# Attention rewritten: two heads of a pair in two row tiles, operands placed by DMA

## The chip, the core and the metric

The kernel runs on one core of a Trainium2 chip. The metric is the device time of one execution in microseconds; the median of three runs is given. PE is TensorE, DVE is VectorE, ACT is ScalarE, POOL is GpSimd, SP is SyncE, which here only issues DMAs.

## The reference

One decoder layer on x of 4 batches x 512 tokens x 256 features: self attention, cross attention to a context of the same size, and a mixture of eight experts. Cut to the attention, which is what the change touches (q, k, v are projections of a normalised x, in cross attention k and v of the context; 16 heads of 16 features):

```
scores = einsum('bhqd,bhkd->bhqk', q, k) / 4
scores = where(mask == 0, -1e9, scores)
attn = softmax(scores)
out = einsum('bhqk,bhkd->bhqd', attn, v)
x = x + out.reshape(b, n, d) @ W_out + b_out
```

The mask is in cross attention alone. Self attention normalises its input twice (its own layer norm behind the one of the layer).

## The kernel before

`attention` is called twice, for self (names with s_) and cross attention (x_); `experts` follows and isn't touched. A call first prepares weights (a block of its own: each weight as a high part in fp32r and a low part, the remainder), then runs a second block, in which each engine has its own program and semaphores order them.

The work is cut into 16 steps: 4 batches x 4 groups of 4 heads (g = 0 to 3), and a step into 8 units. Products are made in fp32r; to keep the precision, K and Q are held as high and low parts, so a head's 16 features take 48 rows of the contraction. In a step, for the group of that step, `scores_transposed` (L608, with the mask added by a second product in L611 for cross attention) makes keys x queries, two products a unit; ACT takes the exponentials (L727); `weighted_values` (L621) multiplies them by V, four heads in four column tiles of 32, once for each of four key tiles; V has a column of ones, so that the sums come out with the values. The maxima that the exponentials need come from `scores` (L596), queries x keys, one group ahead; DVE takes the maximum of each (L819, L822), and splits the 16 maxima of a group into two parts for the item M (L827, L829).

Everything else goes as items through two banks of PSUM, at places in the units that `items` lists: T (transposes of the normalised x and of the context), K, Q, V (projections), KD and QD (the products L556 that spread a pair's keys and queries over the rows, with a 0/1 matrix `select`; ACT copies them to KT and QT with the other head masked, L711, L714), M (maxima transposed to rows 96 to 127 of QT, L566, L716), MT (mask transposed), SUM and R (L571, L577: sums of a group transposed, inverted on 16 columns by DVE, L777, spread, transposed back, and multiplied, L782) and OUT (output projection, L586, added to x by DVE, L786). ACT reads T, K, Q, KD, QD and M; DVE reads V, MT, SUM, R and OUT; POOL makes the low parts (L448), splits the normalised result (L467, L469), places V and converts the mask. SP issues only loads of the inputs.

The order on each engine is written out by hand, with loops (Fori) over the batches; each engine takes its instructions in order. In the preparation the items of batch 0 run one after the other, the norms of the other three batches run on DVE (`norms_of`, self attention only), and the first group's scores are made between the items. At the end the last group's SUM, R and OUT run alone.

## Time and profile before

| | us |
|---|---|
| median of 3 runs | 2421.38 (2420.9 to 2422.66) |
| the profiled execution | 2431.87 |
| its span, first to last instruction | 2430.0 |
| PE busy in the span | 2090.1 (86%) |
| DVE busy | 1526.2 (63%) |
| ACT busy | 1123.2 (46%) |
| POOL busy | 651.2 (27%) |
| mean granted clock of PE | 0.930 |

The shares are means over stages with different limits. Preparation and self attention fill the span up to about 441 us, cross attention up to about 920; the experts take the rest. In rows of the trace a group gives the line, the engine, the operation, what it writes and reads, the shape, the count, then the busy time in all and the mean in ns, and then idle time before it with what ended it. Matmul durations include their pipeline, so the distance of two starts tells more of PE's pace.

### The profile page before, as it was taken

To read this page: it belongs to the slowest core of one execution; us is meant where nothing else is said; L and a number is where in the kernel's file an instruction comes from. 1 tells how busy PE (TensorE), PEld (TensorE's weight loads), DVE (VectorE), ACT (ScalarE), POOL (GpSimd) and SP (SyncE) were. 2 spreads that over 40 slices of the span, in tenths; PEclk is the share of its full clock that TensorE was granted. 3 is DMA by queue.
4 is the path that set the end of the run, shared out by engine and by line. 5 is a ranking of instruction groups with operands and counts; after the bars stand their busy time and mean duration, and the time that the engine had idled before them with its cause. 6 is when DMAs were issued, how large, how long until landed. Compare 5 with 4: busy or idle time off the path is not lost. (4 is left out here: it accounts for less than half of the span.)

```text
span 2430.0 us, 37921 instructions
## 1 busy us (share of the span) xinstructions
PE 2090.1 (86%) x12304; PEld 1641.4 (68%) x12304; DVE 1526.2 (63%) x2948; ACT 1123.2 (46%) x1606; POOL 651.2 (27%) x532
## 2 busy tenths in 40 slices
PE   2898899489999996976969694889999999999995
PEld 1565555355555545765858583778988998898895
DVE  8666665465565546585837481666776776777674
ACT  2666666246565551321212121544664664565552
POOL 3222121424133113068777762000000001001001
PEclk9999999789999996888989796999999999999997
DMA  2000000100000008075757689999998999999962
GB/s 73 1 1 0 0 0 1 56 18 27 10 17 1 0 1 225 33 247 189 262 181 264 202 302 342 422 369 356 385 389 344 384 386 353 377 386 372 357 265 70
DMA packets 142039, 465.69 MB, mean 192 GB/s; under 512 B 20803, under 2 KB 92738, under 8 KB 112656
## 3 DMA queue, kind: packets, MB, share of 16 engines
q1 hardware_dynamic: 134960, 457.68, 49.5%
q0 software_dynamic: 7008, 7.18, 1.6%
q8 instruction: 31, 0.51, 0.1%
q14 instruction: 40, 0.33, 0.0%
HBM read 379.39 MB, written 87.56 MB: 192 GB/s over the span
## 5 line engine op out<-in xcount | busy, mean ns | idle before, releaser
L1777 PE MATMUL psum<-k_w,k_basis_h 128*128 128x256 f32 (+1 forms) x3648 | 815.4, 320 | 35.4 <-DVE k_basis_l L1851 35.4
L1777 PEld LDWEIGHTS psum<-k_w,k_basis_h 128*128 128x128 f32 x3648 | 600.0, 190 | 95.8 <-DVE k_basis_l L1851 18.3
L1777 PE MATMUL psum<-k_w,k_basis_l 128*128 128x256 f32 (+1 forms) x1824 | 581.0, 319 | 0.0
L1777 PEld LDWEIGHTS psum<-k_w,k_basis_l 128*128 128x128 f32 x1824 | 345.5, 189 | 28.2
L1746 ACT ACTIVATE k_square<-k_a,marks 128x1024 f32<-128x1024 f32 x152 | 173.8, 1143 | 386.8 <-DVE k_a L1870 302.0
L1724 POOL DMA_INDIRECT out<-k_Y,k_token x38 | 66.5, 1749 | 882.7 <-DVE k_Y L1918 791.6
L1851 DVE SCALAR_TENSOR_TENSOR k_basis_l<-k_square,k_basis_h 128x1024 fp32r<-128x1024 f32 x228 | 279.4, 1226 | 7.8
L819 DVE CUSTOM_DVE_ANT_0 psum<-psum,x_mask_bias 128x512 f32<-128x512 f32 x256 | 176.3, 704 | 142.6 <-PE psum L596 111.2
L1487 ACT ACTIVATE m_hidden<-psum,m_b 128x512 f32<-128x512 f32 x128 | 88.1, 688 | 370.1 <-PE psum L1427 332.6
L1749 ACT ACTIVATE k_square<-k_square 128x1024 f32<-128x1024 f32 x228 | 242.1, 1062 | 7.2
L822 DVE TENSOR_REDUCE s_neg_max<-psum 128x1 f32<-128x512 f32 x256 | 168.2, 687 | 97.7 <-PE psum L596 97.7
L1848 DVE TENSOR_SCALAR k_basis_h<-k_square 128x1024 fp32r<-128x1024 f32 x228 | 157.7, 692 | 92.8 <-ACT k_square L1749 83.8
L1515 DVE CAST m_hid_h<-m_hidden 128x512 fp32r<-128x512 f32 x128 | 109.8, 857 | 146.8 <-ACT m_hidden L1487 145.8
L1439 PE MATMUL psum<-m_w_h,m_hid_h 128*128 128x256 f32 x512 | 152.0, 297 | 30.4 <-DVE m_hid_l L1517 20.8
L727 ACT ACTIVATE x_probsT<-psum 128x512 f32<-128x512 f32 x256 | 142.9, 598 | 63.4 <-PE psum L611 60.8
L1427 PE MATMUL psum<-hT_h,m_w_h 128*128 (+1 forms) x256 | 108.4, 423 | 64.3 <-POOL m_w_l L1400 64.3
L727 ACT ACTIVATE s_probsT<-psum 128x512 f32<-128x512 f32 x256 | 140.6, 599 | 47.2 <-PE psum L608 46.0
L1305 POOL TENSOR_TENSOR c_low<-c_raw,c_high 128x1024 fp32r<-128x1024 f32 x64 | 156.4, 2444 | 5.3
L1439 PE MATMUL psum<-m_w_l,m_hid_h 128*128 128x256 f32 x512 | 149.7, 292 | 0.0
L1439 PE MATMUL psum<-m_w_h,m_hid_l 128*128 128x256 f32 x512 | 149.6, 292 | 0.0
L1517 DVE TENSOR_TENSOR m_hid_l<-m_hidden,m_hid_h 128x512 fp32r<-128x512 f32 x128 | 138.5, 1082 | 4.4
L596 PE MATMUL psum<-x_KT,x_QT 128*128 128x512 f32 x256 | 120.9, 491 | 21.2 <-DVE x_neg_max L819 16.9
(319 smaller groups left out, 3700.9 us busy)
## 6 DMA issues: line engine op xcount, KB each, us to landing
k_w<-w_split SPq DMA_DIRECT2D x76, 2048.0 KB, 9.7
k_w<-w_split SPq DMA_DIRECT2D x152, 1024.0 KB, 8.4
c_raw<-in_kan_sl_W SPq DMA_DIRECT2D x64, 512.0 KB, 5.9
w_split<-c_high SPq DMA_DIRECT2D x64, 512.0 KB, 2.9
w_split<-c_low SPq DMA_DIRECT2D x64, 512.0 KB, 4.0
listed<-d_blank SPq DMA_DIRECT2D x1, 8712.0 KB, 28.4
k_taken<-listed SPq DMA_DIRECT2D x20, 264.0 KB, 2.8
x_mask<-in_mask SPq DMA_DIRECT2D x4, 1024.0 KB, 5.4
```

The costliest lines, as they stand in the source:

```text
L596: pe.matmul(psum[:, S_BANK + s % 2, :], QT[:, h // 2, t * P:(t + 1) * P], KT[:, h, :], start=True, stop=True).then_inc(scores_ready, 1)
L727: act.activation(probsT[:, t % 2, 2 * (u % 2) + i, :], psum[:, C_BANK + c % 3, :], ACT.Exp).then_inc(probs_ready, 1)
L819: ins = dve.tensor_tensor_reduce(out=bank, in0=bank, in1=mask_bias[:, s // 4, :], scale=-1.0, scalar=3e38, op0=ALU.add, op1=ALU.min, accum ...
L822: ins = dve.tensor_reduce(out, bank, AX_X, ALU.max, negate=True)
L1305: pool.tensor_tensor(low, raw, high.bitcast(F32), ALU.subtract).then_inc(self.low_ready, 1)
L1439: ins = pe.matmul(out, hid[:, f % 4, at], w[:, f, :],  start=(f == 0 and i == 0 and t % 2 == 0), stop=(f == FC - 1 and i == 2), skip_group ...
L1517: dve.tensor_tensor(hid_l[:, f % 4, :], hidden[:, f % 2, :], hid_h[:, f % 4, :].bitcast(F32), ALU.subtract).then_inc(hidden_ready, 1)
L1746: ins = act.activation(s, a1[:], ACT.Tanh, bias=const["grid"][:, u:u + 1])
L1749: act.activation(s, s, ACT.Square).then_inc(square_ready, 1)
L1777: ins = pe.matmul(o, x[:, r, q, at], w[:, part, q, :], start=(first and q == 0 and i == 0 and opens), stop=(last and q == 3 and i == 2), s ...
L1848: dve.tensor_scalar(basis_h[:, r], s, -1.0, None, ALU.add).then_inc(basis_high, 1)
L1851: dve.scalar_tensor_tensor(low, wide, 1.0, high.bitcast(F32), ALU.subtract, ALU.subtract).then_inc(basis_ready, 1)
```

## The change

- K, Q: no KD and QD. The base parts stay as they are (128 rows of features, high and low), and SP copies the rows of each head by DMA into KT and QT: high, low, high of K beside high, high, low of Q, 16 rows each, 6 transfers a head (`place`). The even head of a pair goes to rows 0 to 47, the odd one to rows 64 to 111, so KT has one plane a pair. `place` of a group waits for the low part of its Q and until the batch before has made all its transposed scores of that group.
- Scores: `scores` and `scores_transposed` take the two heads of a pair in two row tiles (tile positions 0 and 64). The scores are made in pairs, in three banks instead of two, and one and a half groups ahead: in units 0 to 3 the second half of the next group, in units 4 to 7 the first half of the group after that. In cross attention the mask's product now comes first for both heads.
- Maxima: M gives 8 rows (two parts of four heads); ACT copies them to `max_rows`, and SP sends them by four DMAs to rows 48, 49, 112 and 113 of QT (`send_rows`); KT has ones there. The transposed scores of a step wait for them.
- Sums: V's padding is all ones, so rows 16 to 31 of each column tile of the result hold the sum 16 times. DVE inverts the whole 128x512 tile (`invert`, unit 2 of the next step), SP copies the inverse sums by four DMAs onto the rows of the values (`shift`), and DVE multiplies (`normalise`, unit 4, waits for the shift). SUM and R go.
- One bank for the items; other places for them; normalisation of the next batch in g = 0; a tile of its own for the next V; all loops written out, waits on constants.
- Preparation: T, K and Q of the first half, V; then the norms on DVE; then the scores, with the second half of K and Q (and MT) between them; SP places all four groups and sends the first rows. The clearing of KT by DVE (L334) and the load of `select` go.

```diff
-    S_BANK, C_BANK, ITEM_BANK, O_BANK = 0, 2, 5, 7
...
+    S_BANK, C_BANK, ITEM_BANK, O_BANK = 0, 3, 6, 7
...
-        ahead, group = divmod(g + 2, HG)
-        if not (last and ahead):
-            for i, (at_k, at_q) in enumerate(((2, 3), (5, 6)) if g == 2 else ((0, 1), (2, 5))):
-                put(at_k, "KD", ahead, GP * group + i)
-                put(at_q, "QD", ahead, GP * group + i, late=(g == 2 and i == 0))
-        if not first:
-            put(2, "SUM", -1 if g == 0 else 0, (g - 1) % HG, late=True)
-            put(4, "R", -1 if g == 0 else 0, (g - 1) % HG)
-        if not (last and g == HG - 1):
-            put(7, "M", *divmod(g + 1, HG))
...
+        if cross and b + 1 < B and g == 0:
+            put(1, "T", b + 1, 0, late=True)
+            put(3, "T", b + 1, 1, late=True)
+        if b + 1 < B and g == 1:
+            put(0, "T", b + 1, SRC * KC - 2, late=True)
+            put(1, "T", b + 1, SRC * KC - 1, late=True)
+            put(3, "K", b + 1, 0)
+            put(4, "Q", b + 1, 0)
+            put(6, "V", b + 1, 0, late=True)
+            put(7, "V", b + 1, 1, late=True)
+        if b + 1 < B and g == 2:
+            put(1, "K", b + 1, 1)
+            put(2, "Q", b + 1, 1)
+        if cross and b + 1 < B and g == 3:
+            for t in range(TT - 1):
+                put(2 * t + 2, "MT", b + 1, t, late=True)
+        if cross and b > 0 and g == 0:
+            put(2, "MT", b, TT - 1, late=True)
+        if q + 1 < STEPS_:
+            put(5, "M", *divmod(q + 1, HG))
+        if b > 0 and g == 0:
+            put(6, "OUT", b - 1, 0, late=True)
+            put(7, "OUT", b - 1, 1, late=True)
...
+    first_items = [("T", 0, i) for i in range(SRC * KC)] + [("K", 0, 0), ("Q", 0, 0), ("V", 0, 0), ("V", 0, 1)]
+    between = [("K", 0, 1), ("Q", 0, 1)] + [("MT", 0, t) for t in range(TT if cross else 0)]
+    last_items = [("OUT", B - 1, 0), ("OUT", B - 1, 1)]
...
+        group, s = (q + 1, HALF + 2 * u) if u < UNITS // 2 else (q + 2, 2 * u - HALF)
+        return [(group, s), (group, s + 1)] if group < STEPS_ else []
...
-        QT = sb("QT", [P, HP, S], F32R)
+        KT, QT = sb("KT", [P, HP, S], F32R), sb("QT", [P, HP, S], F32R)
...
+        max_cols, max_rows = sb("max_cols", [P, TT, 4, 2], F32R), sb("max_rows", [8, S], F32R)
...
-        OT = sb("OT", [P, 2, S])
-        inv_sums, inv_rows = sb("inv_sums", [P, TT, 4]), sb("inv_rows", [P, TT, 4, PAD])
+        OT, inv = sb("OT", [P, 2, S]), sb("inv", [P, 2, S])
...
+                for n, at in enumerate((KT[32:64].bitcast(F32), KT[96:P].bitcast(F32), V[:])):
+                    pool.memset(at, 1.0).then_inc(cleared, 1)
...
+                def place(b, g):
+                    c = g // 2
+                    sp.wait_ge(low_ready, b * SPLITS + SPLIT_OF["Q", c] + 1)
+                    if b:
+                        sp.wait_ge(scoresT_ready, ((b - 1) * HG + g + 1) * SCORES)
+                    for head in range(4 * g, 4 * g + 4):
+                        rows = slice(HD * (head % 8), HD * (head % 8) + HD)
+                        for w, (at, parts) in enumerate(((KT, (0, 1, 0)), (QT, (0, 0, 1)))):
+                            for n, part in enumerate(parts):
+                                to = 64 * (head % 2) + HD * n
+                                sp.dma_start(at[to:to + HD, head // 2, :].bitcast(F32),
+                                             (base_h, base_l)[part][rows, c, w, :].bitcast(F32)).then_inc(placed[g], 16)
+                def send_rows(q):
+                    wait_read(sp, ("M", *divmod(q, HG)))
+                    for j in range(4):
+                        to = 64 * (j % 2) + 3 * HD
+                        sp.dma_start(QT[to:to + 2, GP * (q % HG) + j // 2, :].bitcast(F32),
+                                     max_rows[2 * j:2 * j + 2, :].bitcast(F32)).then_inc(rows_in, 16)
+                def shift(q):
+                    sp.wait_ge(inverse_step, 2 * q + 1)
+                    for j in range(4):
+                        sp.dma_start(inv[PAD * j:PAD * j + HD, q % 2, :], inv[PAD * j + HD:PAD * (j + 1), q % 2, :]
+                                     ).then_inc(shifted, 16)
...
+                for g in range(HG):
+                    place(0, g)
+                send_rows(0)
+                for q in range(STEPS_):
+                    b, g = divmod(q, HG)
+                    if g == 0 and b > 0:
+                        place(b, 3)
+                    if b + 1 < B and g >= 2:
+                        place(b + 1, g - 1)
...
+                            sp.dma_start(CTX[:], ctx_rows[b + 2]).then_inc(ctx_in, 16)
+                    if q > 0:
+                        shift(q - 1)
+                    if q + 1 < STEPS_:
+                        send_rows(q + 1)
+                    if b + 1 < B and g == 1:
+                        place(b + 1, 0)
...
-                    elif kind == "SUM":
-                        pe.wait_ge(o_out, b * HG + i + 1)
...
-                    elif kind == "R":
...
+                            ins = pe.matmul(out[0:8, t * P:(t + 1) * P], max_cols[:, t].rearrange("p j w -> p (j w)"),
+                                            ident_r, start=True, stop=True)
...
+                def scores(pair):
+                    for q, s in pair:
+                        b, g = divmod(q, HG)
+                        n, t, j = q * SCORES + s, s // 4, s % 4
+                        if s == 0:
+                            pe.wait_ge(placed[g], PLACED * (b + 1))
+                        if n >= 3:
+                            pe.wait_ge(max_ready, n - 2)
+                        at, p = slice(64 * (j % 2), 64 * (j % 2) + 3 * HD), GP * g + j // 2
+                        pe.matmul(psum[:, S_BANK + n % 3, :], QT[at, p, t * P:(t + 1) * P], KT[at, p, :],
+                                  start=True, stop=True, tile_position=(64 * (j % 2), 0)).then_inc(scores_ready, 1)
...
+                def scores_transposed(q, u):
+                    g, t, p = q % HG, u // 2, GP * (q % HG) + u % 2
+                    c = 2 * (UNITS * q + u)
+                    if u == 0:
+                        pe.wait_ge(rows_in, 64 * (q + 1))
                     if cross:
-                        ins = pe.matmul(out_c, ident_b, mask_biasT[:, t, :], start=False, stop=True)
-                    ins.then_inc(scoresT_ready, 1)
-                def weighted_values(b, g, t):
-                    pe.wait_ge(probs_ready, b * TILES + 4 * (TT * g + t) + 4)
+                        for i in range(2):
+                            if c + i >= 3:
+                                pe.wait_ge(probs_ready, c + i - 2)
+                            pe.matmul(psum[:, C_BANK + (c + i) % 3, :], ident_b, mask_biasT[:, t, :],
+                                      start=True, stop=False)
+                    for i in range(2):
+                        if not cross and c + i >= 3:
+                            pe.wait_ge(probs_ready, c + i - 2)
+                        at = slice(64 * i, 64 * i + 3 * HD + 2)
+                        pe.matmul(psum[:, C_BANK + (c + i) % 3, :], KT[at, p, t * P:(t + 1) * P], QT[at, p, :],
+                                  start=not cross, stop=True, tile_position=(64 * i, 0)).then_inc(scoresT_ready, 1)
...
+                for n in range(SCORES // 2):
+                    scores([(0, 2 * n), (0, 2 * n + 1)])
+                    if n < len(between):
+                        item_products(between[n])
+                scores([(1, 0), (1, 1)])
+                item_products(("M", 0, 0))
+                for n in range(1, HALF // 2):
+                    scores([(1, 2 * n), (1, 2 * n + 1)])
...
+                        if q:
+                            act.wait_ge(rows_in, 64 * q)
+                        act.copy(max_rows[:], src[0:8, :]).then_inc(item_read, 1)
...
+                def invert(q):
+                    dve.wait_ge(o_out, q + 1)
+                    dve.reciprocal(inv[:, q % 2, :], OT[:, q % 2, :]).then_inc(inverse_step, 1)
+                def normalise(q):
+                    o = OT[:, q % 2, :]
+                    dve.wait_ge(shifted, 64 * (q + 1))
+                    dve.tensor_tensor(o, o, inv[:, q % 2, :], ALU.mult).then_inc(inverse_step, 1)
+                if not cross:
+                    prepare_constants(dve)
+                for item in first_items:
+                    read_item(item)
+                if not cross:
+                    dve.wait_ge(x_rest_in, 16)
+                    scratch = OT[:].rearrange("p i (t d) -> p (i t) d", d=D)
+                    norms_of(dve, Count(dve, stats_step, stats_steps[0]), range(TT, NT), scratch)
+                for n in range(SCORES // 2):
+                    maximum(0, 2 * n)
+                    maximum(0, 2 * n + 1)
+                    if n < len(between):
+                        read_item(between[n])
...
+                    for u, (early, late) in enumerate(items(q)):
+                        for item in early:
+                            read_item(item)
+                        for score in scores_of(q, u):
+                            maximum(*score)
+                        if normed_tiles < LN * TT:
+                            layer_norm_tile(b + 1, normed_tiles, steps)
+                            normed_tiles += 1
+                        if u == 2 and q > 0:
+                            invert(q - 1)
+                        if u == 4 and q > 0:
+                            normalise(q - 1)
+                        for item in late:
+                            read_item(item)
+                invert(STEPS_ - 1)
+                normalise(STEPS_ - 1)
```

## Rows read from the trace of the kernel before

**Rows 1.** Busy time in two windows of 50 us, PE first, then PEld, DVE, ACT

```profile
200.00:250.00 50.00, 45.17 (x237) 28.05 (x234) 31.01 (x50) 32.17 (x57) 15.18 (x12) 0.93 0.00 0
650.00:700.00 50.00, 48.86 (x275) 28.12 (x268) 29.73 (x80) 32.81 (x59) 20.23 (x14) 1.00 0.10 32
```

**Rows 2.** Timeline of ACT: start, duration; the copies of weighted values

```profile
165.32 0.59 ACT L734 COPY s_OT<-psum 128x512 f32<-128x512 f32 x1
...
260.47 0.59 ACT L734 COPY s_OT<-psum 128x512 f32<-128x512 f32 x1
...
537.74 0.58 ACT L734 COPY x_OT<-psum 128x512 f32<-128x512 f32 x1 [0.23 <-PE psum L621]
...
644.31 0.59 ACT L734 COPY x_OT<-psum 128x512 f32<-128x512 f32 x1 [1.38 <-PE psum L621]
```

**Rows 3.** Instructions on the tile s_probsT: min/median/max ns, first and last start

```profile
L727 ACT ACTIVATE s_probsT<-psum x256: 585/597/647, 76.9 to 421.9; 128x512 f32<-128x512 f32 x128
L265 SPq DMA_DIRECT2D s_probsT<-in_w_proj x4: 338/426/455, 1.9 to 3.3; - x4
...
DMA to landing us min/median/max: 5.4/5.7/5.8
```

**Rows 4.** The same for x_probsT

```profile
L727 ACT ACTIVATE x_probsT<-psum x256: 584/597/648, 515.1 to 900.9; 128x512 f32<-128x512 f32 x128
```

**Rows 5.** Timeline of PE in self attention: start, duration

```profile
210.91 0.39 PE L541 MATMUL psum<-s_source_h,s_wk_h 128*128 128x512 f32 x1
211.14 0.39 PE L541 MATMUL psum<-s_source_l,s_wk_h 128*128 128x512 f32 x1
...
215.99 1.06 PE L621 MATMUL psum<-s_probsT,s_V 128*32 128x512 f32 x8
```

**Rows 6.** Groups by line and shape: one part of the products KD and QD

```profile
L556 PE MATMUL psum<-s_base_h,select 128*128 128x512 f32 x64 | 26.0, 407 | 2.1 <-POOL s_base_l L448 1.9 <-ACT s_QT L714 0.2
```

**Rows 7.** Groups by line and shape on DVE

```profile
L819 DVE CUSTOM_DVE_ANT_0 psum<-psum,x_mask_bias 128x512 f32<-128x512 f32 x256 | 176.3, 704 | 142.6 <-PE psum L596 111.2 <-POOL x_mask_bias L458 21.5 <-issue 7.0
L822 DVE TENSOR_REDUCE s_neg_max<-psum 128x1 f32<-128x512 f32 x256 | 168.2, 687 | 97.7 <-PE psum L596 97.7
L819 DVE DVE_READ_ACCUMULATOR2_ANT x_neg_max<- 128x1 f32 x256 | 36.3, 142 | 0.0
L777 DVE RECIPROCAL s_inv_sums<-psum 128x16 f32<-128x16 f32 x16 | 4.1, 257 | 14.4 <-PE psum L571 13.4
L1085 DVE RECIPROCAL r_inv_total<-r_total 128x4 f32<-128x4 f32 x4 | 0.7, 174 | 1.3 <-ACT r_expd L1014 1.2
L60 DVE TENSOR_TENSOR x_work<-x_inverse 128x16 f32<-128x16 f32 x3 | 0.5, 175 | 0.1
```

**Rows 8.** Timeline of SP's issues at the start

```profile
1.94 1.77 SPq L265 DMA_DIRECT2D s_probsT<-in_w_proj  x4
3.75 0.43 SPq L265 DMA_DIRECT2D s_ln_affine<-in_ln_scale  x1
```

**Rows 9.** Line 1288, transfers of 512 KB from SBUF: issue to landing

```profile
DMA to landing us min/median/max: 2.6/3.8/9.6
```

**Rows 10.** Timeline of the preparation of self attention

```profile
32.70 4.01 DVE L242 BATCH_NORM_STATS2 s_stats<-X 128x6 f32<-128x256 f32 x12
...
42.42 1.26 POOL L448 TENSOR_TENSOR s_base_l<-s_full,s_base_h 128x512 fp32r<-128x512 f32 x1 [0.45 <-ACT s_base_h L708]
...
57.05 1.29 DVE L822 TENSOR_REDUCE s_neg_max<-psum 128x1 f32<-128x512 f32 x2
```

**Rows 11.** Timeline of the end of self attention

```profile
423.68 0.58 ACT L734 COPY s_OT<-psum 128x512 f32<-128x512 f32 x1 [1.19 <-PE psum L621]
...
429.96 1.26 POOL L469 TENSOR_TENSOR s_OT_l<-s_OT,s_OT_h 128x512 fp32r<-128x512 f32 x1
```

**Rows 12.** Windows of 2 us, columns as in rows 1, the clock behind POOL

```profile
200.00:202.00 2.00, 0.23 (x4) 0.00 (x0) 1.85 (x4) 0.39 (x1) 1.26 (x1) 1.00 0.00 0
...
208.00:210.00 2.00, 2.00 (x9) 0.20 (x8) 0.00 (x0) 1.97 (x3) 0.23 (x1) 0.50 0.00 0
```

More of the change, by code:

```diff
@@ L488, in step @@
[L488 to L496 removed]
+                for item in first_items:
+                    if item[0] in ("T", "K", "Q"):
+                        low_part(item)
@@ L666, in step @@
+                for q in range(STEPS_):
+                    for u, (early, late) in enumerate(items(q)):
+                        for item in early:
+                            item_products(item)
+                        scores_transposed(q, u)
+                        scores(scores_of(q, u))
+                        if u == 1 and q > 0:
+                            weighted_values(q - 1, TT - 1)
                         if u in (3, 5, 7):
-                            weighted_values(b, g, u // 2 - 1)
@@ L749, in step @@
+                for item in first_items + between + [("M", 0, 0)]:
+                    read_item(item)
+                for q in range(STEPS_):
+                    for u, (early, late) in enumerate(items(q)):
+                        for item in early:
+                            read_item(item)
+                        exponentials(q, u)
+                        if u == 1 and q > 0:
+                            take_weighted(q - 1)
                         for item in late:
-                            read_item(item, b, n)
@@ L843, in step @@
-                def step(b, g, n, first, last):
-                    ahead, group = divmod(g + 1, HG)
-                    s = normed = 0
-                    if g == 1 and not last:
-                        steps = Count(dve, ln_step, b * NORM_STEPS)
-                    for u, (early, late) in enumerate(items(g, first, last)):
-                        if not (last and ahead):
-                            for _ in range(SCORES_IN[u]):
-                                maximum(b + ahead, group, s)
-                                s += 1
-                            if g == 1 and not last and normed < LN * TT:
-                                layer_norm_tile(b + 1, normed, steps)
-                                normed += 1
-                        for item in early + late:
-                            read_item(item, b, n)
-                            n = next_item(n)
@@ new lines, in _ @@
+                if not cross:
+                    dve.wait_ge(x_rest_in, 16)
[6 more added lines that the diff above has]
+                        read_item(between[n])
+                for s in range(HALF):
+                    maximum(1, s)
```

574 lines of the change are left out of this document (198 added, 376 removed).

## The prediction

> **What bounds the kernel now.** I read the shares by stage first, then the period of a batch, then PE's order of work, then what DVE and SP pay for one instruction. In both attention stages PE is the engine without slack: it is busy 45 of 50 us in self attention and 49 of 50 in cross attention, while DVE and ACT are busy some 30 [rows 1]. The copy of the weighted values comes once a step, so every fourth one gives the period of a batch: 260.47 - 165.32 = 95.2 us in self and 644.31 - 537.74 = 106.6 in cross attention [rows 2]. From the first to the last exponential the stages last 345 and 386 us [rows 3, 4]. All that the change can win or lose is there, in the preparation ahead of them and in the short chain behind; the experts are untouched.
>
> **The change, part by part.**
>
> *PE.* A 512-column product starts 0.23 us after the one before, and one block of weighted values (eight instructions in four column tiles) takes 1.06 [rows 5]. The 32 score products of a step so cost 7.4 us and the four blocks 4.2. If the two products of a pair run side by side in two row tiles, 16 x 0.23 = 3.7 us go. KD and QD go, 64 and 64 products in each attention [rows 6], that is 8 x 0.23 = 1.9 us a step; SUM and R go with them. So PE sheds at least 5.6 us of the 24 to 27 of a step and stops being the bound wherever another engine needs more than about 18. ACT loses the copies of KD and QD and stays below 12 (16 exponentials of 0.60 [rows 3] are 9.6).
>
> *DVE.* One maximum costs 168.2/256 = 0.66 us in self and (176.3 + 36.3)/256 = 0.83 in cross attention [rows 7], 10.5 and 13.3 a step, as before. New is a reciprocal over 128x512 in place of one over 128x16. No row shows that shape. Lower end: an ordinary pass over 512 elements, 0.69. Upper end: 512 times the whole price per element of the small one, 257/16 x 512 = 8.2 us. The two small reciprocals give a slope of (257 - 174)/12 = 6.9 ns an element, where an ordinary operation on 16 elements takes 175 in all [rows 7]; so I take 0.26 + 496 x 6.9 ns = 3.7 us. The slope agrees that it is no ordinary pass. DVE then needs in a plain step 16 maxima, two small instructions (0.35), 3.7, and a multiplication of 0.7: 15.3 in self, 18.1 in cross attention. Since the maximum queue is only three banks deep and PE runs in order, a block of weighted values between two pairs starves DVE for about 0.4 us in every second unit (four maxima 2.6, PE's loop around the block 3.0): 16.8 in self; in cross attention the two mask products and PE's loop (about 3.9 for two units) set the pace, about 19.
>
> *SP.* New on its queue are 24 placing transfers a group, four of rows and four shifts a step, 1024 in all. The four transfers from 16-row slices at the start take 3.75 - 1.94 = 1.81 us, 0.45 each [rows 8]; the cheapest of them was 0.34 [rows 3]. At 0.45 a group is a train of 10.8 us, and it stands in the queue ahead of the shift for which DVE waits at unit 4. Landing is bounded by 2.6 us, the shortest of the large transfers [rows 9], and by 5.7, that of those four [rows 3], which stood behind others; below 2.6 is possible since both ends are on chip. I take 2.6. From the reciprocal's end the shift so needs 3 x 0.45 + 2.6 = 4.0 us.
>
> Now the steps of a batch, t counted from DVE's first maximum, in self attention. Plain (g=1): reciprocal from 4.1 to 7.8, shift landed at 11.8, DVE there at 11.2, wait 0.6; with the items T, K, Q, V, which PE can only partly do under the reciprocal, about 21.8 us (before, this step is the long one too). g=3: the train may start when the step before has made its last transposed scores, at about -2.5, and frees SP at 8.3; landed at 12.3, a wait of 1.1; then 0.7 and three units of 1.5 and the tail: 19. g=2: the train of the next batch's first group is sent behind the rows of g=1, from about -7, its own train follows; SP is free at 14.6 to 16, landed at 20, and DVE, the maxima and so PE stand for 9 us: 25, and 27 since the clock drops in such a gap (below). g=0: eight normalisations and the output with its two products of 24 instructions: 26. Sum 93.8 against 95.2. The first batch has no output and no reciprocal in its first step (83.8), the last no next batch to prepare and its last 24 maxima were taken early (64.3): 335.7 against 345, -9. In cross attention, by the same steps, 24.5, 21, 27.5 and 28, 101 a batch, 91 for the first, 75 for the last: 368 against 386, -18.
>
> *Preparation.* Before, the lower part of Q is done at 43.7, the twelve other tiles' norms run on DVE from 32.7 to 57.05 and the maxima follow [rows 10]; the first exponential is at 76.9. After, DVE reads V first (about 45), so the norms end at about 67.5; the second half of K and Q is asked for only behind the first maximum, so its placing starts at about 73.5; two trains, 21.6, the rows, 4.0: the first exponential at 99 to 100, +23. The 4.9 us that DVE no longer spends on clearing KT are in that. In cross attention four trains in a row, 43 us, from the lower part of Q at about 479, and the rows behind them, give 526 to 528 against 515.1 [rows 4], +13.
>
> *Ends.* Before, from the last copy at 423.68 to the last lower part at 431.2: 7.5 us [rows 11]. After: copy 0.6, reciprocal 3.7, shift 4.0, multiplication 0.7, POOL 1.9: 10.9. Twice +3.4, +7.
>
> *At nothing.* The loops become straight code and waits on constants: PE's waits for the profile's issue are not counted as a gain. One item bank in place of two: items stand a unit or more apart, and only the preparation feels it (counted). The two clearings of 32 rows of KT take the place of one of the same size on POOL, which waits for the weights anyway. The mask and context loads keep their place on SP ahead of the shift of g=1, where no train stands.
>
> Sum: -9 - 18 + 36 + 7 = **+16 us**. The profiled execution took 2431.9 (span 2430.0), 10.5 above the median of 2421.4; so 2448 in a like profile, and 2421.4 + 16 = **2437** as the median.
>
> **The rivals.**
>
> *The trains are short (not slower).* If SP issues at the cheapest price seen, 0.34, a train is 8.2: g=2 wins 5.2 in each of six batches (31), g=0 and g=3 up to 2.6 in some seven steps (18), the preparation 2.6 for each of six to eight trains (21): 70 less, 2367. A reciprocal at 0.69 would alone win about 3 us in the twelve to fourteen steps without a train, 42: 2395; both, 2325. For it: 0.34 was measured. Against: it was the first of its row, the others were slower. It decides below about 0.42 us an issue.
>
> *Row tiles don't run side by side, or PE falls to half clock (slower still).* Each pair that runs one after the other costs 0.23, 3.7 us a step; where PE sets the pace, in 14 cross steps, 52, in self attention about half, 26: 2515. That is also the case in which the change doesn't do what it says. In the DVE-bound regime the second product of a pair waits for a maximum that the first doesn't, which pulls them apart. PE is busy 0.23 of the 2 us from 200 on, at a granted clock of 1.00 (2.4 GHz), and at 208 to 210, fully busy, it has 0.50 (1.2 GHz) [rows 12]; if the reciprocal makes such a gap in each step, about 3 us are lost in each of 28 steps, 84: 2521. By it, at an estimated 0.1 us each, a cross step would lose some 3 us and the time be about 2490. No row prices the drain by itself.
>
> *No difference that shows.* If the items hide better under the reciprocal than I count (2 us in each of six g=1 steps), 2425.
>
> **How the numbers follow.** Forecast 0.47 (mostly 2415 to 2460), short trains or a cheap reciprocal 0.30, PE still the bound 0.23. 0.2% (5 us) is about what a measurement of this kernel can tell from no change. Of the forecast 0.30 is slower by more, 0.10 within, 0.07 faster; of the second 0.27 is faster; of the third all is slower. Faster 0.34, same 0.12, slower 0.54. The upper ends of the reciprocal (4.5 us more in some 24 steps, 2545) and of the landing (3.1 more for each shift that is waited for, 28 times, 2524) I hold for unlikely, being farthest from their rows, and they lie in the same direction as the third case. The range of 2350 to 2510 takes in the short trains and most of the third case; the forecast's own is 2415 to 2460.
>
> **What would show it.** Right: a mean of the 128x512 reciprocal near 3.7; 768 placing issues near 0.45 each; DVE's multiplication waiting on a transfer, longest in g=2; first exponentials near 99 and 527; batch periods near 94 and 101; paired products starting within a few tens of ns. Wrong: a reciprocal under 1 us, trains under 9 us, DVE never waiting for a transfer, or PE as busy as before with the clock at half.

## The result, and the profile after

The changed kernel takes 2577.08 us (median of 4 runs, 2574.92 to 2586.54) beside 2421.9 of the kernel before on the same chip: a ratio of 1.0649, 95% interval 1.0621 to 1.0676, slower by 155 us. The profiled execution took 2579.13 us, its span is 2577.3 and its mean granted clock 0.841 (2430.0 and 0.930 before). The engines on the page (busy time, share, instructions):

```profile
PE 2031.9 (79%) x11506; PEld 1490.4 (58%) x11536; DVE 1559.1 (60%) x2907; ACT 992.5 (39%) x1414; POOL 652.3 (25%) x530
```

The exponentials of the two attentions (minimum, median, maximum in ns; first and last start):

```profile
L656 ACT ACTIVATE s_probsT<-psum x256: 569/597/648, 111.3 to 508.3; 128x512 f32<-128x512 f32 x128
L656 ACT ACTIVATE x_probsT<-psum x256: 591/597/648, 639.1 to 1056.9; 128x512 f32<-128x512 f32 x128
```

Windows over the two stages that these starts mark out (length, then busy time of PE, PEld, DVE, ACT and POOL, and the granted clock):

```profile
111.00:508.00 397.00, 309.32 (x1356) 134.27 (x1352) 230.09 (x340) 170.48 (x321) 69.34 (x66) 0.66 0.12 30
639.00:1057.00 418.00, 320.03 (x1661) 129.96 (x1686) 242.10 (x572) 179.61 (x334) 92.55 (x81) 0.83 0.16 39
```

Against [rows 3, 4]: self attention's preparation ends 34 us later (111.3 for 76.9) and its stage lasts 397 us for 345; cross attention's preparation, from the last exponential of self attention to its own first, takes 130.8 for 93.2, its stage 418 for 386. That is 34 + 52 + 38 + 32 = 156 us up to the last exponential of cross attention. The rest, mostly the untouched experts, takes 9 us less in this execution (1520.4 for 1529.1), so the two spans differ by 147; the medians differ by 155. PE averages 309/397 and 320/418 at clocks of 0.66 and 0.83, where it was busy 45 and 49 of 50 us in [rows 1].

The waits lead to SP. Its timeline in the step g=2 of the second batch (start, duration, line; x2 and x4 are issues in one row):

```profile
251.02 2.44 SPq L361 DMA_DIRECT2D s_QT<-s_max_rows  x4
253.56 0.54 SPq L353 DMA_DIRECT2D s_KT<-s_base_h  x1
254.13 0.59 SPq L353 DMA_DIRECT2D s_KT<-s_base_l  x1
254.77 0.58 SPq L353 DMA_DIRECT2D s_KT<-s_base_h  x1
255.39 1.22 SPq L353 DMA_DIRECT2D s_QT<-s_base_h  x2
...
268.72 0.53 SPq L353 DMA_DIRECT2D s_KT<-s_base_h  x1
...
283.20 0.59 SPq L353 DMA_DIRECT2D s_QT<-s_base_l  x1
283.83 2.48 SPq L368 DMA_DIRECT2D s_inv<-s_inv  x4
```

A placing transfer follows the one before by 0.63 us. Two trains of 24 stand behind one another, from 253.56 to 283.83, 30.3 us, and only then comes the shift, for which DVE has been waiting. DVE, then PE, then two copies of the weighted values on ACT, one batch apart:

```profile
287.72 0.69 DVE L751 TENSOR_TENSOR s_OT<-s_OT,s_inv 128x512 f32<-128x512 f32 x1 [15.56 <-DMA s_inv<-s_inv]
```

```profile
289.06 0.79 PE L549 MATMUL psum<-s_KT,s_QT 48*128 48x512 f32 x1 [13.54 <-DVE s_neg_max L734]
```

```profile
189.13 0.59 ACT L663 COPY s_OT<-psum 128x512 f32<-128x512 f32 x1 [1.76 <-PE psum L577]
...
297.57 0.59 ACT L663 COPY s_OT<-psum 128x512 f32<-128x512 f32 x1 [1.76 <-PE psum L577]
```

DVE stands for 15.6 us at the multiplication, the maxima stand behind it in DVE's order, and PE stands for 13.5 behind the maxima. The batch between these copies takes 108.4 us; [rows 2] had 95.2. Over the two stages the waits of DVE's multiplication add up to 161 us (idle before it, times):

```profile
  DMA x_inv<-x_inv: 80.5, 16
  DMA s_inv<-s_inv: 80.3, 13
```

And the reciprocal, by its tile (minimum, median, maximum in ns):

```profile
L746 DVE RECIPROCAL s_inv<-s_OT x16: 3342/3343/3353, 131.6 to 512.5; 128x512 f32<-128x512 f32 x16
```

### The profile page after: what moved, and what is told of

Same layout as the page of the kernel before. It is cut to its first block and busy times, and to the rows that moved or that the text cites. A ratio compares the mean times of both kernels' runs of the same rounds, so it can differ in the third digit from the quotient of the medians.

```text
span 2577.3 us, 34844 instructions
## 1 busy us (share of the span) xinstructions
PE 2031.9 (79%) x11506; PEld 1490.4 (58%) x11536; DVE 1559.1 (60%) x2907; ACT 992.5 (39%) x1414; POOL 652.3 (25%) x530
## 5 line engine op out<-in xcount | busy, mean ns | idle before, releaser
L734 DVE TENSOR_REDUCE s_neg_max<-psum 128x1 f32<-128x512 f32 x256 | 160.6, 679 | 81.9 <-PE psum L549 81.7
L549 PE MATMUL psum<-s_KT,s_QT 48*128 48x512 f32 x256 | 108.7, 602 | 85.1 <-DVE s_neg_max L734 62.7
L1445 DVE TENSOR_TENSOR m_hid_l<-m_hidden,m_hid_h 128x512 fp32r<-128x512 f32 x128 | 146.1, 1141 | 4.4
```

The costliest lines, as they stand in the source:

```text
L549: pe.matmul(psum[:, S_BANK + n % 3, :], QT[at, p, t * P:(t + 1) * P], KT[at, p, :], start=True, stop=True, tile_position=(64 * (j % 2), 0) ...
L734: ins = dve.tensor_reduce(out, bank, AX_X, ALU.max, negate=True)
L1445: dve.tensor_tensor(hid_l[:, f % 4, :], hidden[:, f % 2, :], hid_h[:, f % 4, :].bitcast(F32), ALU.subtract).then_inc(hidden_ready, 1)
```

## The experiments

Twelve kernels were run, each an edit of the changed kernel or of another of the twelve. The theory (A): a placing transfer costs SP 0.63 us and not 0.45; the trains are 15.2 us and stand in front of the shift and of the first maxima. The rivals: PE at half clock, whatever SP does (B); the reciprocal on DVE, or the row tiles (C). Ratios are to runs of the kernel before on the same chip; an interval that holds 1 means that no difference shows.

| | median, us | ratio and 95% interval |
|---|---|---|
| the change | 2577.1 | 1.0649 [1.0621, 1.0676] |
| e1_order | 2510.1 | 1.0340 [1.0307, 1.0373] |
| e2_merged | 2409.3 | 0.9943 [0.9923, 0.9963] |
| e3_both | 2423.8 | 1.0003 [0.9986, 1.0021] |
| e4_noinv | 2561.4 | 1.0573 [1.0553, 1.0593] |
| e5_fullrows | 2396.2 | 0.9873 [0.9857, 0.9890] |
| e6_merged_noinv | 2341.2 | 0.9648 [0.9631, 0.9664] |
| e7_rowsfirst | 2404.6 | 0.9919 [0.9901, 0.9936] |
| e8_probe | 2611.4 | one run, a probe |
| e9_poolnorm | 2397.3 | 0.9883 [0.9866, 0.9901] |
| e10_seventeen | 2465.5 | 1.0168 [1.0148, 1.0189] |
| e11_plain_fullrows | 2574.5 | 1.0615 [1.0597, 1.0633] |
| e12_quarters | 2403.8 | 0.9922 [0.9906, 0.9939] |

### The order on SP (e1_order)

```diff
-                    if g == 0 and b > 0:
-                        place(b, 3)
-                    if b + 1 < B and g >= 2:
-                        place(b + 1, g - 1)
...
                     if q > 0:
                         shift(q - 1)
+                    if behind:
+                        place(*behind, 0)
                     if q + 1 < STEPS_:
                         send_rows(q + 1)
+                    if behind:
+                        place(*behind, 1)
```

> Edit: SP's queue is put in another order. In each step the shift comes first, then half of the placing train (12 transfers), the rows of the maxima, and the other half; nothing else changes. Theory A (a train of 24 issues at 0.63 us, 15.2 us, stands in front of the shift): DVE's waits for the shift, 80 us in self and 77 in cross attention, fall to 1 or 2 us a step, some 20 in each; the two-train gap of 15 us in g=2 goes; steps come to 25-27 us; the preparation stays (first exponentials at 111 and 639 less what self attention saves). Time 2577 - 100 = about 2475 (2450 to 2515). Rival B (PE at half clock is the bound, whatever SP does): the waits go but the granted clock stays near 0.65 in self attention and the time falls by less than 40, above 2537. Rival C (the reciprocal and the row tiles are what costs): no change beyond 15 us.

2510 us, 67 less, of the 100 expected, though within the range given. The waits for the shift went as expected, from 80.3 to 20.7 us in self attention and from 80.5 to 20.5 in cross attention. But half a train now stands in front of the rows of the maxima, and part of the wait turned up there. What ended the idle time of DVE's multiplication in self attention, and what PE's transposed scores waited for in self and in cross attention (us, times, longest):

```profile
  DMA s_inv<-s_inv: 20.7, 13
```

```profile
PE psum L569 <- DMA s_QT<-s_max_rows: 52.9, 7, 24.6
PE psum L563 <- DMA x_QT<-x_max_rows: 35.9, 5, 19.8
```

The changed kernel has just one such wait in each attention, that of the preparation, which stayed:

```profile
PE psum L567 <- DMA s_QT<-s_max_rows: 24.5, 1, 24.5
PE psum L561 <- DMA x_QT<-x_max_rows: 18.4, 1, 18.4
```

So 28 and 17 us of waiting for rows are new. The place of a train matters, and in this order its halves still stand in front of what PE waits for.

### Half the issues (e2_merged), and both (e3_both)

```diff
-                        for w, (at, parts) in enumerate(((KT, (0, 1, 0)), (QT, (0, 0, 1)))):
-                            for n, part in enumerate(parts):
+                        for n, parts in enumerate((slice(1, 3), slice(0, 3, 2), slice(1, 4, 2))):
...
+                            sp.dma_start(KQ[to:to + HD, head // 2, :, :].bitcast(F32),
+                                         base[rows, c, parts, :].bitcast(F32)).then_inc(placed[g], 16)
```

> Edit: keys and queries lie in one tile, the parts of the base in one, so that one transfer of 16 rows x 2 x 2 KB takes the place of two of 16 x 2 KB: 12 in a group instead of 24, the same bytes. The order on SP stays. Theory A with a price per issue: a transfer still costs about 0.6 us of SP, the train is 7.6 us; the preparations get shorter by 15 us (self, two of four trains behind the last low part) and 30 us (cross, four trains), each wait for the shift by up to 7.6, in g=2 by up to 15. Time about 2577 - 45 - 90 = 2440 (2410 to 2490). Rival A2, a price per byte or row: an issue costs 1.2 us, the trains stay at 15 us and the time within 15 of 2577. Rival B (half clock whatever SP does): only the preparation's 45 are won, about 2530.

2409 us: 168 less than the change, 0.6% below the kernel before, and just below the 2410 to 2490 of theory A. An issue of twice the bytes has the same price, by the tile x_KQ (minimum, median, maximum of all 192 in cross attention, ns):

```profile
L354 SPq DMA_DIRECT2D x_KQ<-x_base x192: 517/596/1459, 493.5 to 812.0; - x192
```

The exponentials, the waits of DVE's multiplication, and the windows of the stages:

```profile
L657 ACT ACTIVATE s_probsT<-psum x256: 570/597/641, 96.1 to 429.1; 128x512 f32<-128x512 f32 x128
L657 ACT ACTIVATE x_probsT<-psum x256: 591/597/642, 535.8 to 883.6; 128x512 f32<-128x512 f32 x128
```

```profile
  DMA s_inv<-s_inv: 23.7, 13
  DMA x_inv<-x_inv: 19.3, 14
```

```profile
96.00:430.00 334.00, 293.88 (x1364) 125.92 (x1364) 230.02 (x340) 170.61 (x322) 69.79 (x66) 0.72 0.19 36
536.00:884.00 348.00, 300.46 (x1659) 122.58 (x1686) 242.57 (x572) 179.69 (x334) 92.45 (x81) 0.92 0.24 47
```

The stages win 64 and 70 us, the preparations 15 and 24. Theory A holds and a price by bytes falls; so does B as the main cause, since the time went while the clock in self attention rose only from 0.66 to 0.72.

> Edit: the order of e1_order and the merged transfers of e2_merged together. Theory A: the preparations win 45 us and the waits for the shift nearly go: 2577 - 45 - 110 = about 2420 (2390 to 2460), that is near the kernel before. Rival B: above 2490. Rival C: not below e2_merged by more than 10.

2424 is what theory A had (2420), but there is no gain on top: it is 0.6% above e2_merged (the intervals don't meet), as rival C has it, since e2_merged had won by itself more than was expected of it. A train of 7.6 us in front of the shift hides behind the reciprocal, as the waits of e2_merged show, while half of one in front of the rows does not: PE's transposed scores waited 11.1 us in six places for rows in self attention.

### The forecast's own train (e10_seventeen)

```diff
+                            if n < 2 and (n == 0 or head % 4):
...
+                                continue
+                            for w, part in enumerate(range(parts.start, parts.stop, parts.step or 1)):
...
-    PLACED = 16 * 2 * 2 * 2 * 3
+    PLACED = 16 * 17
```

> Edit: the tiles of e2_merged, but only 7 of 12 pairs of transfers in a group are merged, so that a train has 17 issues. At the 0.632 us from issue to issue that the trace shows, a train is 10.7 us, as long as the 10.8 that the prediction had worked out from 24 issues at 0.45. Theory A1 (the price of an issue is the only term of the prediction that was mis-sized): 2437, the forecast, or 2415 to 2460. Theory A2 (the price is the larger part; the rest is PE at half clock and steps that are longer than the forecast's): between the trains of 24 and of 12 in proportion, 2577 - 168 x 7/12 = 2479 (2460 to 2500).

A train of the length that the prediction had used (10.8 to 10.9 us here) gives 2465.5, in the range of A2 and above that of A1, and a ratio of 1.0168; the forecast of 2437 is a ratio of 1.0062. Of the forecast's error, 1.0649 - 1.0062 = 0.0587 or 142 us, the price of the issue so makes 0.0481 or 116, and 26 are left. They are in self attention and in the preparations: by the first and last exponentials the self stage lasts 345.9 (335.7 forecast), cross attention 363.1 (368). With the forecast's own train the batches in the middle come as forecast: in self attention the copies at 173.08 and 266.89 are 93.8 us apart, for 93.8; in cross attention the first three batches take 90, 98 and 100 us, for 91, 101 and 101. The step g=2 takes 27 to 28 us in self attention, for 27. Nearly all of what is too long in self attention is its last batch, 76 us for 64; there the granted clock falls, to 0.65 from 422 to 441 us and to 0.50 from 441 to 452.

```profile
L662 ACT ACTIVATE s_probsT<-psum x256: 570/597/649, 105.4 to 451.3; 128x512 f32<-128x512 f32 x128
L662 ACT ACTIVATE x_probsT<-psum x256: 591/597/642, 566.0 to 929.1; 128x512 f32<-128x512 f32 x128
```

### What an issue costs (e8_probe)

```diff
+                    for kind in kinds:
+                        for i in range(8):
+                            sp.dma_start(*kind(i)).then_inc(cleared, 16)
+                            n += 16
+                        sp.wait_ge(cleared, 3 + n)
```

> Edit, on the changed kernel: before the first placing train SP issues eight transfers of each of six kinds and waits for them to land after each kind: 16 rows of 2 KB, 16 rows of 1 KB, 16 rows of 1 KB from HBM, 2 rows of 2 KB, 128 rows of 2 KB, 16 rows of 64 B (all but the third from SBUF to SBUF), then three of the first kind one at a time; ACT issues eight of the first kind at its own start. It only measures the price of an issue; the time grows by these some 50 us. Price per issue whatever the size (as e2_merged shows for doubled bytes): all kinds 0.5 to 0.6 us apart, 0.45 for none; the 0.45 of the loads at the start was then something else. Price by rows: 128 rows dearer, 2 rows cheaper by more than 0.2. Price by where the source is: from HBM 0.45, from SBUF 0.6. Landing of one alone: below or at 2 us.

SP's timeline of the probe (16 issues of 16 rows, first 2 KB, then 1 KB; 8 from HBM; 8 of two rows; 8 of 128 rows; 8 of 64 B a row; three one at a time) and ACT's own eight:

```profile
26.04 11.91 SPq L389 DMA_DIRECT2D s_inv<-s_wq_h  x16
39.15 3.59 SPq L389 DMA_DIRECT2D s_inv<-in_w_proj  x8
44.15 4.94 SPq L389 DMA_DIRECT2D s_inv<-s_wq_h  x8
50.21 5.08 SPq L389 DMA_DIRECT2D s_QT<-s_wq_h  x8
57.34 5.00 SPq L389 DMA_DIRECT2D s_inv<-s_wq_h  x8
63.42 4.25 SPq L393 DMA_DIRECT2D s_inv<-s_wq_h  x3
```

```profile
26.04 5.09 ACTq L688 DMA_DIRECT2D s_inv<-s_wq_h  x8
```

From HBM (16 rows of 1 KB) an issue takes 3.59/8 = 0.45 us, the number of [rows 8]. From SBUF to SBUF it takes 0.62, 0.64 and 0.63 for two rows, 128 rows and 64 B a row, and on ACT's queue 0.64. Among these, where the source lies decides, and rows and bytes don't. That 0.45 is the price of any load out of HBM is not shown: in the kernel before, two loads of the experts, 512 KB each in a pattern of four dimensions, take 1.37 us:

```profile
920.77 1.37 SPq L1360 DMA_DIRECT2D m_raw<-in_mlp_W  x2
```

One transfer alone issues in 0.51, and the next follows 1.9 after it, landing included. The kernel took 2611.4 us in its one run, 34 more than the change.

### The reciprocal (e4_noinv, e6_merged_noinv)

```diff
-                    dve.reciprocal(inv[:, q % 2, :], OT[:, q % 2, :]).then_inc(inverse_step, 1)
+                    dve.tensor_copy(inv[:, q % 2, :], OT[:, q % 2, :]).then_inc(inverse_step, 1)
```

> Edit: the reciprocal of the 128x512 tile is replaced by a copy of the tile, so the inversion of the sums is left out (the result is multiplied by the sums instead of divided); shift, waits and multiplication stay. Theory A (SP sets the date of the shift wherever a train stands in front of it): the 2.6 us saved on DVE (3.35 against some 0.7) show only in steps without a train, about 8 of 32, and partly elsewhere: 2577 - 20 to 45 = about 2545. Rival C (the reciprocal in DVE's row is on the path in every step): 32 x 2.65 = 85 us less, about 2492; if its gap also takes PE's clock, less still.

> Edit, on top of e2_merged: the reciprocal replaced by a copy, as in e4_noinv (the inversion of the sums is left out). Theory A (with trains of 24 issues SP hid the reciprocal: 16 us for 32 of them; with trains of 12 DVE's own row is what the step waits for): now 1.3 to 2.6 us in each step, 32 x 2 = 60 less: about 2350 (2325 to 2370). Rival (the reciprocal runs beside PE's work and its price is not on the path, whatever SP does): 16 less as before, 2393.

16 us less on the change, 68 less on e2_merged: the same instruction, and another price on the path. The 16 fall short even of the 20 to 45 that theory A had. Behind long trains DVE would have stood at the multiplication anyway: in e4_noinv its waits for the shift rise from 161 us to 191. Behind short ones most of the 85 us saved shows. So the reciprocal, rival C, is nearly off the path in the change and on it in e2_merged.

### Row tiles (e5_fullrows, e11_plain_fullrows)

```diff
-                        pe.matmul(psum[:, S_BANK + n % 3, :], QT[at, p, t * P:(t + 1) * P], KT[at, p, :],
-                                  start=True, stop=True, tile_position=(64 * (j % 2), 0)).then_inc(scores_ready, 1)
+                        pe.matmul(psum[:, S_BANK + n % 3, :], QT[:, p, t * P:(t + 1) * P], KQ[:, p, j % 2, :],
+                                  start=True, stop=True).then_inc(scores_ready, 1)
```

> Edit, on top of e2_merged: no row tiles. Each head of a pair has a plane of keys of its own with zeros in the other head's rows, and both products of a pair contract over all 128 rows, one behind the other, without a tile position. The rows of ones in the keys are zeros, so the subtraction of the maxima is left out; the transfers, waits and counts are those of e2_merged. Theory A (two row tiles side by side spare PE one product's time a pair, 0.23 at full and 0.43 at half clock, where PE is the engine waited for): 16 pairs x 0.23 = 3.7 us in the some 25 steps in which DVE waits for PE at all, half of it hidden: 2409 + 45 = about 2455 (2430 to 2500). Rival B (row-tiled products with half the rows are what leaves the clock at 0.50 for so long): the clock of self attention rises from some 0.75 to over 0.9 and the time falls to 2400 or below.

> Edit: the changed kernel with its 24 transfers, without the row tiles alone (as in e5_fullrows: a plane of keys for each head with zeros in the other's rows, 128 rows contracted, products one behind the other; the subtraction of the maxima is left out). Theory A (SP's trains set the steps; the row tiles buy nothing, since what they spare in PE's time they give back in clock): 2577 - 15 = about 2562 (2545 to 2580), granted clock of self attention up from some 0.64. Rival B (the half clock that row tiles leave behind is the main loss): the clock above 0.9 and the time below 2520. Rival D (row tiles spare PE time on the path here): 2577 + 3.7 x 16 = above 2600.

On e2_merged the kernel without row tiles is 0.7% faster (0.9873, 0.9943); on the change itself the two can't be told apart (1.0615, 1.0649). PE does run a pair side by side: in the changed kernel at full clock a pair beside a change of tiling starts 0.34 us before what follows it, and one with a pair before and behind it 0.24; two products by themselves take 0.46 [rows 5]. The lines of both (the second pair of the second fence is followed after 0.24):

```profile
882.14 0.50 PE L567 MATMUL psum<-x_QT,x_KT 50*128 50x512 f32 x2
882.48 0.41 PE L549 MATMUL psum<-x_KT,x_QT 48*128 48x512 f32 x2
882.82 1.07 PE L577 MATMUL psum<-x_probsT,x_V 128*32 128x512 f32 x8
```

```profile
263.19 0.51 PE L567 MATMUL psum<-s_QT,s_KT 50*128 50x512 f32 x2
263.52 0.41 PE L549 MATMUL psum<-s_KT,s_QT 48*128 48x512 f32 x2
263.76 0.39 PE L567 MATMUL psum<-s_QT,s_KT 50*128 50x512 f32 x1
```

So a change of tiling costs about 0.1 us, and as the pairs mostly stand in this kernel one spares about 0.12, not 0.23.

The stages of e5_fullrows, for those of e2_merged above:

```profile
99.00:414.00 315.00, 274.00 (x1364) 147.08 (x1362) 229.75 (x339) 169.46 (x322) 68.05 (x64) 0.91 0.20 38
519.00:873.00 354.00, 316.44 (x1690) 173.23 (x1688) 241.46 (x572) 180.18 (x334) 92.49 (x81) 0.94 0.23 46
```

In cross attention, at a clock of 0.92 with and 0.94 without them, the row tiles win 5 us (347.8 for 353.2 from first to last exponential). In self attention the clock is 0.72 with them and 0.91 without, and they lose 19 (333.0 for 314.5). With the row tiles taken out of the change alone (e11_plain_fullrows), the clock of self attention went from 0.66 to 0.85 and the time stayed; DVE still waits 164 us for the shift there, so SP's trains set the steps as before:

```profile
113.00:503.00 390.00, 288.93 (x1363) 155.33 (x1361) 230.29 (x339) 169.91 (x322) 68.03 (x64) 0.85 0.13 31
```

That the lower clock goes with the row tiles is shown; why the chip grants less there isn't, nor how much of the 19 us is the clock's.

### Tries at a better version (e7_rowsfirst, e9_poolnorm, e12_quarters)

```diff
-                for g in range(HG):
+                for g in range(2):
                     place(0, g)
                 send_rows(0)
+                for g in range(2, HG):
+                    place(0, g)
```

> Edit, on top of e2_merged: in the preparation SP sends the rows of the first maxima behind the second placing train instead of behind the fourth; the trains of the third and fourth group follow, and are needed half a step later. Theory A (the four trains are on the path of both preparations): two trains of 7.6 us leave the path, the first exponentials come 10 to 15 us earlier in self (96.1 before) and about 15 in cross attention: 2409 - 25 = about 2384 (2375 to 2395). Rival (the rows wait for the maxima, which end no earlier, or the step then waits for the third train): less than 8 us, above 2400.

A miss, as the rival has it: 2404.6, six us by the ratios, with intervals that overlap. Self attention starts 8.6 us earlier (87.5). In cross attention the preparation shrinks by 1.4 only. There the trains of e2_merged were not on the path: they end at 528.9 us, just as PE makes the product M of the maxima at 529.1, so the rows wait for the maxima in either order.

e9_poolnorm puts the multiplication on POOL:

```diff
-                    dve.tensor_tensor(o, o, inv[:, q % 2, :], ALU.mult).then_inc(inverse_step, 1)
+                    pool.tensor_tensor(o, o, inv[:, q % 2, :], ALU.mult).then_inc(norm_step, 1)
```

> Edit, a version made of what the runs point to: merged transfers (e2_merged), no row tiles (e5_fullrows; here the rows of the maxima lie in rows 112 to 115, two for each head, so that the maxima are subtracted as in the changed kernel), rows ahead of the third and fourth train (e7_rowsfirst), and the multiplication by the inverse sums on POOL instead of DVE, so that POOL and not DVE waits for the shift. Theory A (with short trains DVE's row sets the steps): DVE sheds 32 x 0.69 = 22 us and its waits for the shift, 43 us in both attentions; 2396 - 5 - 40 = about 2350 (2335 to 2375). Rival (POOL's longer multiplication beside DVE slows both, or the normalised result comes late for the output): not below 2385.

A miss, as the rival has it: 2397, as e5_fullrows. DVE's waits for the shift, 43 us, are gone, but its maxima now wait 63 us for PE in self attention instead of 52, in cross attention 82 instead of 67, and its addition of the output waits 16 us more in both: most of the time is lost at later waits. POOL's multiplication takes 1.27 us where DVE's took 0.69. The kernel differs from e5_fullrows in the order of the rows and the subtraction of the maxima too, so what the move to POOL alone is worth isn't shown.

```diff
-                    dve.reciprocal(inv[:, q % 2, :], OT[:, q % 2, :]).then_inc(inverse_step, 1)
+                    at = slice(n * P, n * P + P)
+                    dve.reciprocal(inv[:, q % 2, at], OT[:, q % 2, at]).then_inc(inverse_step, 1)
```

> Edit, on top of e9_poolnorm: the reciprocal of a step is made in four pieces of 128x128, one behind each maximum of the units 2 and 3, instead of one of 128x512 behind unit 2. DVE's work stays the same but for the start of three more instructions; its longest stop falls from 3.34 to some 0.85 us. Theory A (what the reciprocal still costs is the stop: the three banks of scores fill up, PE stands, and its clock goes with it; replaced by a copy it gave back 68 us with short trains): a third to two thirds of that, 2397 - 35 = about 2362 (2345 to 2380). Rival E (DVE's row as a whole sets the steps, whatever the size of its pieces): within 8 us of 2397.

A miss too, as rival E has it: 2404, 6 above e9_poolnorm. A quarter costs 0.94 us, not 0.85. What the edit aimed at came: PE's scores wait 5.3 us for DVE's maxima in self attention, 19.1 before. But the pieces push the last maxima of a group back, and the products M, which stand next in PE's order, waited 16.7 us for them in self attention, 10.4 before; the waits for the rows behind them rose from 5.0 to 9.7. One of the waits of M on PE's timeline:

```profile
251.26 0.40 PE L539 MATMUL psum<-ident_r,s_max_cols 128*8 128x128 f32 x4 [1.42 <-DVE s_max_cols L754]
```

The best versions are e5_fullrows and e9_poolnorm, 1.2 to 1.3% below the kernel before. Of the two only e9_poolnorm subtracts the maxima, as the reference's softmax needs for large scores.

## Why the prediction was wrong

The direction was right, the size was not: 2577 lies outside the range of 2350 to 2510.

- **The step that failed** is "At 0.45 a group is a train of 10.8 us". It measured 0.63 and 15.2. The 0.45 came from loads out of HBM [rows 8], and every DMA of the kernel before has HBM at one end; none goes from SBUF to SBUF, so no row had the price. The text gave no upper end for the issue, though the loads at 920.77 (0.69 each) would have been one, and named only the cheaper 0.34 as a rival. That left the range open on the wrong side: with the price that was measured the same sum has 4.4 us more for each train, twice that in g=2, where 27 was forecast and 36 came. e10_seventeen isolates this term: 116 of 142 us. By the counts of the prediction's own rival of short trains (six g=2, some seven others, eight in the preparations) 4.4 us a train make about 119, an estimate.
- **The place** was right: the trains in front of the shift, the longest wait in g=2, four trains in cross attention's preparation. There 43 us were forecast, and SP was at it from 572.40 to 633.68, 61.
- **Landing** was forecast at 2.6 us and is 1.9, and the end of self attention, from its last copy at 511.87 to the last lower part, takes 10.5 for 10.9; both are small beside the trains.
- **The reciprocal** was forecast at 3.7 us and takes 3.34; by the two small ones' slope it was no guess. By the repeat count of 8 in the Trainium skill, "VectorE: DVE Perf Modes", section "First, the fixed hardware budget", the estimate was 4.3; the trace has less.
- **The pace of DVE**, 16.8 us a plain step, was to set the steps of self attention. With trains of 15.2 us it didn't: e4_noinv has only 16 of the 85 us of the reciprocals on the path.
- **The rival of short trains** named the right lever, the price of an issue, and looked for it on the cheaper side. What it promised for trains of 8.2 us (2367) came for 7.6 as 2409.
- **The rival of row tiles that don't work side by side** is refuted as put: they do, 0.24 a pair between pairs and 0.34 beside a change of tiling. The 0.1 us between the two is the price of the change. The Trainium skill, "TensorEngine Tiling (Array Packing)", section "Key Properties", has the engine drain at a change of mode, and the trace agrees. The prediction's saving of 3.7 us a step was so about twice too large, an estimate from these distances. The rival's second half, the lower clock, happened: 0.66 in self attention. For the change the row tiles, clock and all, cost nothing that e11_plain_fullrows can show; with short trains they cost 19 us in self attention.
- **The 26 us left** are only in part placed. The profile of e10_seventeen, 8 us below its median, has 10 too many in the self stage, nearly all in its last batch, 11 in the two preparations and the end between them, and 5 too few in cross attention. That its runs are the longer the lower the granted clock (2457.7 at 0.878, 2469.9 at 0.864) speaks for the clock, which the forecast had only in the gaps of g=2; it isn't shown.

## What to carry to other kernels

Price a DMA issue from a row of the same kind, both ends compared, or leave its upper end open; the queue of many small transfers here cost by their number, and merging two transfers into one gave 168 us here where moving them about gave 67. Before a train is put on a queue, list what stands behind it and who waits for that. A saving on an engine that isn't the last (the reciprocal behind long trains, row tiles, DVE's multiplication) showed little or nothing here until what ended later was mended, so measure it again afterwards.

## What the runs showed of the hardware that was not expected

- In a train an issue from SBUF to SBUF takes 0.62 to 0.64 us of its queue, for 64 B to 2 KB a row and for 2 to 128 rows on SP, and for 16 rows of 2 KB on ACT (e8_probe). From HBM it takes 0.45 for 16 rows of 1 KB on SP, and 0.69 for the two loads at 920.77.
- With the row-tiled products, PE stayed at a granted clock of 0.50 (1.2 GHz): after the gap of 13.5 us it is busy throughout, and the clock is still there at 298 to 300.

```profile
290.00:292.00 2.00, 2.00 (x11) 0.48 (x9) 2.00 (x4) 1.07 (x2) 2.00 (x2) 0.50 0.07 16
298.00:300.00 2.00, 2.00 (x8) 0.90 (x4) 1.31 (x3) 1.83 (x5) 0.00 (x0) 0.50 0.18 47
```

- A reciprocal of 128x512 takes 3.34 us, of 128x128 0.94: 6.3 ns an element and 0.14 us for the start.
- A change between a row-tiled pair and other products costs PE about 0.1 us at full clock (0.34 beside 0.24, the changed kernel).
